# Column halves or column quarters of the TensorE array for the projections, FFN and output products of a two-layer transformer block

### What does this kernel compute?

```python
xn = _layernorm(x)
x = x + attn0(xn, w_qkv, w_out, b_out) + ffn0(xn, ...)      # 16 heads of 64, causal
xn = _layernorm(x)
x = x + attn1(xn, Wq, Wk, Wv, Wo, lambdas, ln_w, ln_b) + ffn1(xn, ...)

qkv = xn @ w_qkv;  sim = q @ k.T + slopes * rel;  out = softmax(sim) @ v;  out @ w_out + b_out
y = silu(h @ w1 + fc1_bias);  z = y @ w2 + fc2_bias;  ffn = residual + 0.5 * z
```

### What does the change do?

Every float32 product that was written as two products of 64 columns is written as four products of 32 columns, in the same order of partitions, with the same operands, the same sums over k and f and the same single increment after the last. `pv0` only has its constant renamed.

```diff
+QUARTER = P // 4
-WAYS = {}
@@ project
-                width = P // WAYS.get(name.rstrip("0123456789"), 2)
                 for k in range(pieces):
                     c = T // pieces
-                    for left in range(0, P, width):
-                        r = slice(left, left + width)
+                    for left in range(0, P, QUARTER):
+                        r = slice(left, left + QUARTER)
                         last = pe.matmul(t[r, c * k:c * (k + 1)], w(k)[:, r], x(k), start=True, stop=True)
@@ ffn_second
-                        for j in range(2):
-                            at = P * k + DH * j
-                            last = pe.matmul(t[DH * j:DH * (j + 1), D * k:D * (k + 1)], y[:, f, at:at + DH], w2[:, l, D * f:D * (f + 1)],
+                        for left in range(0, P, QUARTER):
+                            at = P * k + left
+                            last = pe.matmul(t[left:left + QUARTER, D * k:D * (k + 1)], y[:, f, at:at + QUARTER], w2[:, l, D * f:D * (f + 1)],
                                              start=f == 0, stop=f == NF - 1)
@@ attention_out
-                        for j in range(2):
-                            at = P * k + DH * j
-                            last = pe.matmul(t[DH * j:DH * (j + 1), D * k:D * (k + 1)], att[:, ATT_SLOT[p], at:at + DH], wout[:, p, :],
+                        for left in range(0, P, QUARTER):
+                            at = P * k + left
+                            last = pe.matmul(t[left:left + QUARTER, D * k:D * (k + 1)], att[:, ATT_SLOT[p], at:at + QUARTER], wout[:, p, :],
                                              start=c == 0 and k == 0, stop=c == HP - 1, skip_group_check=True)
```

More of the change, by code:

```diff
@@ L1532, in pv0 @@
                         base = 2 * PT0 * (p % 2) + TURN_OFF[j, k]
-                        for left in (DH * j, DH * j + DH // 2):
-                            r = slice(left, left + DH // 2)
+                        for left in (DH * j, DH * j + QUARTER):
+                            r = slice(left, left + QUARTER)
                             last = pe.matmul(t[r, P * k:T], v0[:, p % NBUF, k, r], pt[:, base:base + WIDTH[k]],
```

### What does the profiler show before the change?

The page is one execution under the profiler, slowest core; times in us unless marked ns, Lnnn a source line. Parts: engine busy times, 40 slices in busy tenths (PEclk is TensorE's granted clock), DMA queues, the critical chain, the costliest instruction groups (busy, mean ns, idle before and its releaser), DMA issues.

```text
span 2511.5 us, 65021 instructions
## 1 busy us (share of the span) xinstructions
PE 2373.4 (95%) x24448; PEld 1133.8 (45%) x24448; DVE 1856.3 (74%) x5637; ACT 1880.9 (75%) x4707; POOL 1421.6 (57%) x1356
## 2 busy tenths in 40 slices
PE   6999999999999999999999999999999999999877
PEld 3554444444444445444444444445444444444421
DVE  4557777776877778777776877778777776876775
ACT  4866787778778777787778778777787778778545
POOL 5866475665656456474665656456475665656311
PEclk9999999999999999999999999999999999999998
DMA  3002020200202002020200202002020200202020
GB/s 97 5 17 41 2 60 3 49 14 6 56 2 56 6 19 44 2 60 2 47 16 6 56 2 56 6 19 44 2 60 2 49 13 6 56 2 52 6 56 6
DMA packets 59879, 69.37 MB, mean 28 GB/s; under 512 B 11056, under 2 KB 55344, under 8 KB 56368
## 3 DMA queue, kind: packets, MB, share of 16 engines
q1 hardware_dynamic: 59568, 65.21, 11.4%
HBM read 35.04 MB, written 29.36 MB: 26 GB/s over the span
## 4 chain that ended last, share of the span: by engine, by line
PE 73%; ACT 13%; DVE 11%; issue 2%; DMA 1%; POOL 1%; SPq 0%; POOLq 0%; ACTq 0%; DVEq 0%
PE pj L1439 18%; PE pj L1535 10%; PE sc L1503 10%; PE op L1564 7%; PE sc L1520 7%; ACT pt L991 5%; PE pj L1551 5%; DVE mx L1252 5%; PE pj L1459 5%; PE sc L1608 4%; PE sc L1594 4%; ACT pt L969 3%; ACT pq L951 3%; PE pj L1428 2%; DVE pq L1199 2%
## 5 line engine op out<-in xcount | busy, mean ns | idle before, releaser
L820 POOL TENSOR_SCALAR pq<-pq,rsum 128x128 f32<-128x128 f32 (+3 forms) x1024 | 1123.2, 1113 | 751.9 <-DVE rsum L1206 751.3
L1252 DVE TENSOR_REDUCE mx<-sc 128x1 f32<-128x512 f32 x1024 | 656.1, 684 | 197.7 <-PE sc L1608 193.3
L991 ACT ACTIVATE pt<-sc 128x512 f32<-128x512 f32 x1024 | 556.2, 610 | 194.2 <-PE sc L1594 193.8
L951 ACT ACTIVATE pq<-pq,mx 128x128 f32<-128x128 f32 (+3 forms) x1024 | 573.0, 576 | 13.4 <-DVE mx L1199 13.4
L969 ACT ACTIVATE pt<-sc 128x512 f32<-128x512 f32 (+1 forms) x768 | 360.5, 538 | 224.0 <-PE sc L1520 220.9
L1199 DVE CUSTOM_DVE_ANT_0 pq<-sc,relkey 128x128 f32<-128x128 f32 (+3 forms) x1024 | 448.4, 485 | 107.9 <-PE sc L1503 102.4
L1503 PE MATMUL sc<-K,Q 64*128 64x128 f32 (+3 forms) x2048 | 364.7, 453 | 26.8 <-ACT pt L991 16.6
L1535 PE MATMUL pj<-pt,v 128*32 128x512 f32 (+3 forms) x4096 | 303.7, 437 | 2.5 <-ACT y L919 0.5
L1439 PE MATMUL pj<-xnT,wqkv 128*64 128x512 f32 x1024 | 268.5, 622 | 7.3 <-DVE xres L1175 2.9
L1520 PEld LDWEIGHTS sc<-ident,pq 64*128 64x128 f32 x5120 | 198.7, 139 | 167.5 <-issue 123.1
L1564 PE MATMUL op<-pt,v 128*32 128x512 f32 x1920 | 255.7, 605 | 2.1 <-ACT pt L991 1.9
(11 more groups left out here) (117 smaller groups left out, 2813.1 us busy)
## 6 DMA issues: line engine op xcount, KB each, us to landing
scr_p<-y SPq DMA_DIRECT2D x160, 128.0 KB, 2.4
QS<-scr_p SPq DMA_DIRECT2D x30, 384.0 KB, 6.0
KS<-scr_p SPq DMA_DIRECT2D x30, 384.0 KB, 8.6
x_in<-in_L_attn_x SPq DMA_DIRECT2D x16, 256.0 KB, 2.8
scr_p<-tanh SPq DMA_DIRECT2D x32, 128.0 KB, 2.4
out_x<-xres SPq DMA_DIRECT2D x15, 256.0 KB, 2.3
QS<-nrow SPq DMA_DIRECT2D x180, 4.0 KB
wqkv<-in_L_attn_w_qkv SPq DMA_DIRECT2D x1, 1536.0 KB, 6.6
```

What stands on the lines that cost most here:

```text
L820: pool.tensor_scalar(rows, rows, rsum[:, p % NROWS, c:c + 1], None, ALU.mult).then_inc(s_scl, 1)
L951: act.activation(rows, rows, ACT.Exp, scale=-1.0, bias=mx0[:, p % NROWS, c:c + 1], accum_out=lsum[:, p % NROWS, c:c + 1]).then_inc(s_exp0, 1)
L991: act.activation(pt1[:, GS * (m % 2) + 2 * j + h, :], sc[tile_bank(i, "st1", 2 * n + h)][:, :], ACT.Exp, scale=float(DS) ** -0.25).then_in ...
L1252: dve.reduce_max(mx1[:, g % 2, at:at + 1], sc[tile_bank(i, "mx1", 2 * t + h)][:, :], AXIS.X).then_inc(s_mxd1, 1)
```

### How long did it take before?

| | before |
|---|---|
| median of 3 runs | 2517.14 us |
| lowest and highest | 2512.84 and 2519.34 us |
| span of the profiled execution | 2511.5 us |
| mean granted TensorE clock | 0.989 |
| PE busy | 2373.4 us, 95%, 24448 MATMUL |
| PEld busy | 1133.8 us, 45%, 24448 LDWEIGHTS |
| DVE / ACT / POOL busy | 74% / 75% / 57% |
| chain that ended last, by engine | PE 73%, ACT 13%, DVE 11%, issue 2% |
| instructions, all engines | 65021 |

### What did the forecast say?

TensorE was taken as the bound, 95% busy and 73% of the chain: 672 groups, each 10 to 15 ns shorter, give 7 to 10 us, of which 73% is 5 to 7 us less: 2511 us, between 2495 and 2532.

### What happened to the run time?

Change in run time: -0.18%.

The changed kernel takes 2510.73 us (median of 16 runs, 2506.20 to 2515.29), the kernel before 2515.53 us (16 runs, 2512.84 to 2519.34). The ratio is 0.9982, 95% interval 0.9976 to 0.9989: faster by 0.18%, some 4.5 us by the ratio and 4.8 us between the medians.

The account below looks back on a forecast made before the run.

Parts of the forecast that it names:

- the streaming is the same: Whole 128-column products: halves already run two at a time and quarters four at a time, so streaming work stays the same.
- a group of 512 elements is 10 to 15 ns shorter: Products of 512 moving elements: two halves take 1.01 us, existing quarters 0.99 to 1.00; each group some 10 to 15 ns shorter.
- TensorE can start that many: Short products, 13312 quarters after the change: four quarters hold the pace of two halves, 109 ns, one per 27 ns.
- The rival: Short products: quarters need 31 ns each, four take 124 instead of 109 ns; 2553 us; slower by over 0.3%: chance 0.20.
- the same small amount: All changed groups, about 42 per sequence, 672 in all: each shorter by some 10 to 15 ns.
- the share that stays on the path: Chain of waits: 73% of TensorE's saving lies on it, leaving 5 to 7 us less.
- 7 to 10 us saved on TensorE: TensorE's queue over the whole run: 672 groups, each shorter by some 10 to 15 ns, sum to 7 to 10 us.

### Why the prediction came close, and which term missed

The prediction was 5 to 7 us less, 2511 us; measured are 2510.73 us and a ratio of 0.9982 (0.9976 to 0.9989), 4.5 us less. That the time agrees to 0.3 us is partly luck: the gain is a little under the forecast, and the kernel before, taken as 2517.14 us from three runs, is 2515.53 over sixteen. Below, halves are products written as two of 64 columns of the array and quarters as four of 32; a group is one run of them into one bank.

**The main cause of the outcome.** Products in quarters hold TensorE's queue some 10 to 15 ns less per group, and 0.14 us less at the two places per sequence where the change gives neighbours the same tiling. By the groups that the change touches that is about 0.64 us per sequence, and about half of it arrives: 150.39 instead of 150.69 us per sequence.

**Right: the streaming is the same.** Two halves and four quarters both run side by side in the array. FFN down groups of 64 halves or 128 quarters take 3.64 and 3.63 us.

**Right: a group of 512 elements is 10 to 15 ns shorter.** It went from 1.01 to 0.99 to 1.00 us. That it hangs on the columns of the first load is supported by the third width: with whole products of 128 columns for the projections of 512 elements the group takes 1.06 us, its load 189 instead of 137 ns, and the kernel ran at a ratio of 1.0057 (1.0043 to 1.0071). The Trainium skill, "TensorE: Matmul & The Clock Gate", section "LDWEIGHTS (loading the stationary operand)", says that a load's time goes with its columns, divided by 1.2 in nanoseconds. The trace agrees in the slope: 27 ns for 32 columns more, 52 ns for another 64, 0.83 ns per column, on top of about 83 ns in these three loads (110, 137 and 189 ns). It doesn't agree in the duration as a whole, which by that rule is an estimated 27, 53 and 107 ns.

**Right: TensorE can start that many.** The rival was a floor of 31 ns per quarter, as in the transposes, which gave 2553 us. In a run of 128 quarters they come every 27 ns (3.49 us / 128). So the 31 ns of the transposes, whose loads have 128 columns and 64 rows, don't carry over to these products.

**Missed: what stands next to what.** The prediction gave every group the same small amount. In fact two places per sequence give 0.14 us each. Where a product follows another of the same tiling, its weights load while the first still runs: behind a head product in quarters the first loads of an output product in quarters start 0.46 us after that product's own first load, those of an output product in halves 0.99 us after it. With quarters in the output product alone, its group behind a head product in quarters fell from 3.64 to 3.49 us and the one behind score products only to 3.63. A head product moved directly behind an FFN product took 0.86 us behind quarters and 1.00 behind halves. Halves behind halves gain too: in the kernel before, a group of the values costs 0.92 us ahead of another one in halves and 1.02 to 1.03 elsewhere. The Trainium skill, "TensorEngine Tiling (Array Packing)", section "Key Properties", says that a change of the tiling mode, not of the tile alone, drains the engine; the traces agree, and a change costs 0.10 to 0.14 us here.

**Missed: the share that stays on the path.** The prediction called TensorE's waits for other engines small and took 73%, TensorE's share of the chain, though ScalarE and VectorE held 13% and 11% of it. Of 0.64 us saved per sequence, 0.30 stayed, 47%. The 0.64 are summed over the chains of two kernels, halves and quarters, in which the exponentials of the second layer take half their columns and ScalarE is hardly on the chain (3%); in TensorE's own order over one undisturbed sequence, from the start of each group to the start of the next, the groups in question save 0.7 to 0.8 us both there and in the full kernels. The other half went three ways:

- ScalarE: undisturbed sequences (the shortest ones of a run, which agree to 0.03 us) are 0.52 us shorter with the lighter exponentials and 0.42 with the full ones, so it takes back some 0.10 us.
- Longer single sequences: in quarters more of them are 0.2 to 0.6 us too long, which turns 0.42 into the average of 0.30. In one, the output group takes 4.19 instead of 3.63 us with a pause behind 118 of its 128 quarters. The profile names no engine for the pause, and its cause is open.
- The rest, some 0.12 us, is spread over groups that the change doesn't touch, and wasn't isolated.

The two errors, 7 to 10 us saved on TensorE where it was 10 to 12, and 73% on the path where it was 47%, went opposite ways and nearly cancelled. That was luck. TensorE's share of a chain says how much of the path it holds now, not how far it can shrink before another engine's release ends the wait. In the other direction more passes through: whole products for 512 moving elements lengthened their groups by 1.2 us per sequence in TensorE's order, 0.05 us at a time and 0.15 where a neighbour of the same tiling was lost, and 0.99 arrived, some 80%.

### What carries over to other kernels?

Choose the tiling of a product by its neighbours in TensorE's queue: a product behind one of the same tiling starts its weight loads while that one runs, and one behind another tiling starts them only when that one is nearly over, 0.10 to 0.14 us per change here. Don't reorder for it without seeing who releases the next product: a head product moved directly behind an FFN product for 0.14 us cost 0.63 us per sequence in quarters and 0.67 in halves, as TensorE then waited for an exponential of ScalarE. For effects of a few tenths of a per cent, take the distance between the same group in successive sequences from the chain of waits; with quarters in the output product alone it told 0.13 us in 150.7 apart where the interval of the timed runs (0.9987 to 1.0004) held both signs. Look at the sequences one by one as well: an average of twelve mixes the steady pace, 0.42 us shorter here, with single pauses.

### What did the runs show of the hardware?

- Four quarters of 128 moving elements in float32 keep the pace of two halves: 128 MATMULs and 128 LDWEIGHTS in 3.49 to 3.63 us, against 64 of each in 3.64.
- Loads of the column tiles of one product overlap each other almost fully: eight loads of 32 columns, 110 ns each, take 0.16 us. Four loads of an output product in quarters also ran under the matmuls of the head product ahead of it, though both use all 128 rows of the array: they start 0.46 us into a product of 0.99.
- Neighbouring products of the same tiling save 0.10 us (halves behind halves, 0.92 instead of 1.02 us) to 0.14 us (a head product in quarters behind quarters, 0.86 instead of 1.00).
- A float32 load of 128 columns takes 189 ns ahead of a product, but 139 to 145 ns in the transposes against the identity.
- Sixteen executions of the changed kernel differ by 9 us in their span (2504.4 us at a mean granted clock of 0.990, 2513.5 at 0.985), twice the effect of the change. In the profiled one the granted clock was 0.91 from 2360 to 2400 us and 0.76 from 2420 to 2440, in the last sequence.
